# Expert stage of an audio tower: units of two widths, and result sums in alternate PSUM banks

### What is the reference?

```python
xf = layernorm(h).reshape(-1, 128)
probs = softmax(xf @ Wr + br)
vals, idx = top_k(probs, 2)
cw = (one_hot(idx, 8) * vals[..., None]).sum(axis=1)
for e in range(8):
    acc += cw[:, e:e+1] * (relu(xf @ W1[e] + b1[e]) @ W2[e] + b2[e])
return h + acc
```

### What does the change do?

A block that is full gets two wide units (256 rows) for the two experts that come first in its list, those that both of its tiles use ahead of those that one uses. What is left of a block, and the last block, is done in narrow units of one tile (128 rows), at most 29. The number of units stays 75: 30 wide ones, then 13 times two narrow and one wide, then three times one wide and one narrow. A wide unit's block is now known when the program is built, and only its expert comes from a table. Blocks are transposed in 22 of the first 29 units, where it was every second unit. The sums of a unit's two tiles share one PSUM bank, and units alternate between two banks, so that result(u) waits for the sum of unit u-2 where it waited for that of u-1. The table takes more steps on VectorE and TensorE, ahead of the first transpose. A block's store waits for a count of units taken from the order above. Of the diff the table steps are left out but for the last ones.

```diff
-NU = 2 * NB + NP - 1
 SLOTS = BLK * (NB + 1)
+NWIDE = BLK * (NB - 1)
+NNARROW = NP + 1
+NU = NWIDE + NNARROW
+WIDE_FIRST = 30
+TRIPLES = NNARROW - (NWIDE - WIDE_FIRST)
+UNITS_IN_ORDER = ([("wide", i) for i in range(WIDE_FIRST)]
+                  + [step for k in range(TRIPLES)
+                     for step in (("narrow", 2 * k), ("narrow", 2 * k + 1), ("wide", WIDE_FIRST + k))]
+                  + [step for k in range(TRIPLES, NWIDE - WIDE_FIRST)
+                     for step in (("wide", WIDE_FIRST + k), ("narrow", TRIPLES + k))])
+assert len(UNITS_IN_ORDER) == len(set(UNITS_IN_ORDER)) == NU
+TURN_AT = {4 * (t - 2) // 3: t for t in range(2, NB)}
...
+def halves_before(u):
+
+    return sum(2 if kind == "wide" else 1 for kind, _ in UNITS_IN_ORDER[:u])
+
+
+def parts(u):
+
+    return [slice(0, FC * WIDE // 2), slice(FC * WIDE // 2, FC * WIDE)] if UNITS_IN_ORDER[u][0] == "wide" \
+        else [slice(0, FC * TILE)]
...
-        YPS = [ps_norm[:, 0:D], ps_sim[:, 0:D]]
-        HALF = FC * WIDE // 2
+        YPS = [bank[:, 0:BLK * D].rearrange("p (r n) -> p r n", r=BLK) for bank in (ps_norm, ps_sim)]
...
+            for u, (kind, i) in enumerate(UNITS_IN_ORDER):
+                if kind == "wide":
+                    sp.wait_ge(table_ready, 1)
+                    sp.reg_load(expert_at, wtab[0:1, i % 2, i // 2:i // 2 + 1])
+                else:
+                    sp.wait_ge(table_ready, 2)
+                    sp.reg_load(packed, ptab[0:1, i:i + 1])
+                    sp.reg_alu(expert_at, packed, (E - 1) * D, op=ALU.bitwise_and)
                 at = sp.snap(expert_at, min_val=0, max_val=(E - 1) * D) * (2 * F // D)
                 if u >= SLOTW:
-                    sp.wait_ge(h_ps, 2 * (u - SLOTW) + 2)
+                    sp.wait_ge(h_ps, halves_before(u - SLOTW + 1))
...
-                for i in range(2):
-                    at = slice(HALF * i, HALF * i + HALF)
-                    act.wait_ge(h_ps, 2 * u + i + 1)
+                for i, at in enumerate(parts(u)):
+                    act.wait_ge(h_ps, halves_before(u) + i + 1)
                     act.activation(hhi[:, u % 3, at], HPS[u % 2][:, at], ACT.Relu).then_inc(h_high, 1)
...
+                if u in TURN_AT:
+                    t = TURN_AT[u]
+                    copy_x(t)
+                    if t + 1 < NB:
+                        split_high(t + 1)
+                    start_sum(t)
...
+            dve.wait_ge(wide_ps, 1)
+            dve.tensor_copy(etab[:, :, :], WIDE_EXPERT)
+            dve.tensor_scalar(wtab[:, :, :], WIDE_EXPERT, float(D), None, ALU.mult).then_inc(table_ready, 1)
...
+            dve.tensor_scalar(by_narrow[:, :], UPTO, 1.5, WIDE_FIRST + 1.5, ALU.mult, ALU.add)
...
+            dve.tensor_scalar(by_wide[:, 0], block_row[:, :], 2.0, 2.0, ALU.mult, ALU.add)
+            step(dve, dve.tensor_scalar(by_wide[:, 1], block_row[:, :], 6.0, 6.0 - 2 * WIDE_FIRST, ALU.mult, ALU.add))
+            step(dve, dve.tensor_tensor(by_wide[:, 0], by_wide[:, 0], by_wide[:, 1], ALU.max))
+            step(dve, dve.tensor_tensor(by_narrow[:, :], by_narrow[:, :], by_wide[:, 0], ALU.max))
...
-                i = u % 2
-                dve.reg_load(sum_at[i], vtab[0:1, u, 0:1])
-                dve.reg_load(share_at[i], vtab[0:1, u, 1:2])
-                at = dve.snap(sum_at[i], min_val=0, max_val=NB * BLK * ROWF)
-                share = dve.snap(share_at[i], min_val=CW, max_val=NB * BLK * ROWF + CW + E - 1)
-                dve.wait_ge(acc_ready, min(u // 2, NB - 1) + 1)
+                kind, i = UNITS_IN_ORDER[u]
+                if kind == "wide":
+                    dve.reg_load(share_at[u % 2], etab[0:1, i % 2, i // 2:i // 2 + 1])
+                    expert = dve.snap(share_at[u % 2], min_val=0, max_val=E - 1)
+                    dve.wait_ge(acc_ready, i // 2 + 1)
+                else:
+                    dve.reg_load(sum_at[u % 2], vtab[0:1, i, 0:1])
+                    dve.reg_load(share_at[u % 2], vtab[0:1, i, 1:2])
+                    at = dve.snap(sum_at[u % 2], min_val=0, max_val=BLK * NB * ROWF)
+                    share = dve.snap(share_at[u % 2], min_val=CW, max_val=BLK * NB * ROWF + CW + E - 1)
+                    dve.wait_ge(acc_ready, NB)
                 if u >= 1:
                     dve.wait_ge(y_acc, u)
                 dve.wait_ge(y_ps, u + 1)
-                for r in range(BLK):
-                    here = flat[:, ROWF * r:ROWF * r + (NB * BLK + 1) * ROWF]
-                    total = here[:, bass.ds(at, D)]
-                    last = dve.scalar_tensor_tensor(total, YPS[r], here[:, bass.ds(share, 1)], total,
-                                                    ALU.mult, ALU.add)
-                last.then_inc(y_acc, 1)
+                if kind == "wide":
+                    for r in range(BLK):
+                        t = BLK * (i // 2) + r
+                        ins = dve.scalar_tensor_tensor(row[:, t, 0:D], YPS[u % 2][:, r], row[:, t, CW:CW + E][:, bass.ds(expert, 1)],
+                                                       row[:, t, 0:D], ALU.mult, ALU.add)
+                else:
+                    total = flat[:, bass.ds(at, D)]
+                    ins = dve.scalar_tensor_tensor(total, YPS[u % 2][:, 0], flat[:, bass.ds(share, 1)], total,
+                                                   ALU.mult, ALU.add)
+                ins.then_inc(y_acc, 1)
...
             def hidden(u):
-                pe.reg_load(packed, ptab[0:1, u:u + 1])
-                pe.reg_alu(block_at, packed, 31, op=ALU.bitwise_and)
-                pe.reg_alu(expert_at[u % 2], packed, (E - 1) * D, op=ALU.bitwise_and)
-                x_at = pe.snap(block_at, min_val=0, max_val=NB) * (2 * WIDE)
+                kind, i = UNITS_IN_ORDER[u]
+                if kind == "wide":
+                    n = i // 2
+                    pe.reg_load(expert_at[u % 2], wtab[0:1, i % 2, n:n + 1])
+                    x_high_part, x_low_part = (xT[:, BLK * n:BLK * n + BLK, k, :] for k in range(2))
+                    cols = WIDE
+                    pe.wait_ge(x_sbuf, n + 1)
+                else:
+                    pe.reg_load(packed, ptab[0:1, i:i + 1])
+                    pe.reg_alu(tile_at, packed, 63, op=ALU.bitwise_and)
+                    pe.reg_alu(expert_at[u % 2], packed, (E - 1) * D, op=ALU.bitwise_and)
+                    x_at = pe.snap(tile_at, min_val=0, max_val=BLK * NB) * (2 * TILE)
+                    x_high_part = flat[:, bass.ds(x_at, TILE)]
+                    x_low_part = flat[:, TILE:][:, bass.ds(x_at, TILE)]
+                    cols = TILE
+                    pe.wait_ge(x_sbuf, NB)
                 pe.wait_ge(w1_in[u % SLOTW], 16 * (u // SLOTW) + 16)
-                pe.wait_ge(x_sbuf, min(u // 2, NB - 1) + 1)
                 if u >= 2:
-                    pe.wait_ge(h_low, 2 * u - 2)
-                x_high_part = flat[:, bass.ds(x_at, WIDE)]
-                x_low_part = flat[:, WIDE:][:, bass.ds(x_at, WIDE)]
+                    pe.wait_ge(h_low, halves_before(u - 1))
                 for f in range(FC):
-                    to = HPS[u % 2][:, WIDE * f:WIDE * f + WIDE]
-                    pe.matmul(to, lhsT=w1_at[:, u % SLOTW, 0, TILE * f:TILE * f + TILE], rhs=x_high_part, start=True, stop=False)
-                    pe.matmul(to, lhsT=w1_at[:, u % SLOTW, 0, TILE * f:TILE * f + TILE], rhs=x_low_part, start=False, stop=False)
-                    last = pe.matmul(to, lhsT=w1_at[:, u % SLOTW, 1, TILE * f:TILE * f + TILE], rhs=x_high_part, start=False, stop=True)
-                    if f % 2 == 1:
+                    to = HPS[u % 2][:, cols * f:cols * f + cols]
+                    if kind == "wide":
+                        to = to.rearrange("p (r n) -> p r n", r=BLK)
+                    high, low = (w1_at[:, u % SLOTW, s, TILE * f:TILE * f + TILE] for s in range(2))
+                    pe.matmul(to, lhsT=high, rhs=x_high_part, start=True, stop=False)
+                    pe.matmul(to, lhsT=high, rhs=x_low_part, start=False, stop=False)
+                    last = pe.matmul(to, lhsT=low, rhs=x_high_part, start=False, stop=True)
+                    if cols * (f + 1) in [at.stop for at in parts(u)]:
                         last.then_inc(h_ps, 1)
 
             def result(u):
                 at = pe.snap(expert_at[u % 2], min_val=0, max_val=(E - 1) * D)
-                if u >= 1:
-                    pe.wait_ge(y_acc, u)
-                for r in range(BLK):
-                    pe.matmul(YPS[r], lhsT=ones16[:, :], rhs=b2h[:, bass.ds(at, D)], start=True,
-                              stop=False)
-                for f in range(FC):
-                    if f % 2 == 0:
-                        pe.wait_ge(h_low, 2 * u + f // 2 + 1)
-                    for r in range(BLK):
-                        to = YPS[r]
-                        hi, lo = (h[:, u % 3, WIDE * f + TILE * r:WIDE * f + TILE * r + TILE] for h in (hhi, hlo))
+                kind, _ = UNITS_IN_ORDER[u]
```

(168 more changed lines are left out.)

2 lines of the change are left out of this document (1 added, 1 removed).

### What does the profiler show before the change?

How to read it: one execution, slowest core, us unless ns; L and a number is a source line. 1 busy time by engine, 2 the same in 40 slices (tenths; PEclk the granted TensorE clock), 3 DMA queues, 4 the chain that set the end, 5 groups by cost and what they waited for, 6 DMA issues and landing times.

```text
span 474.1 us, 12075 instructions
## 1 busy us (share of the span) xinstructions
PE 373.8 (79%) x3800; PEld 311.9 (66%) x3800; DVE 303.1 (64%) x928; ACT 224.9 (47%) x611; POOL 202.2 (43%) x216
## 2 busy tenths in 40 slices
PE   0579999989986871138898888898888999999992
PEld 0366676766865651017787777787777888888882
DVE  5854569898788766614656656656556666656652
ACT  1433474675776422034654655655655544444430
POOL 8997002844743566677777711111120321211110
PEclk9855575596589555556999999999999999999998
DMA  7300006234100111144444322222222322322210
GB/s 210 129 1 2 2 1 179 62 79 111 39 18 21 36 38 33 51 130 121 130 142 132 122 88 94 82 84 96 80 80 101 105 101 98 114 94 102 102 35 6
DMA packets 26231, 38.48 MB, mean 81 GB/s; under 512 B 6934, under 2 KB 11910, under 8 KB 26172
## 3 DMA queue, kind: packets, MB, share of 16 engines
q1 hardware_dynamic: 19324, 27.90, 17.4%
q0 software_dynamic: 6848, 9.81, 7.8%
HBM read 11.57 MB, written 6.41 MB: 38 GB/s over the span
## 4 chain that ended last, share of the span: by engine, by line
PE 48%; DVE 19%; ACT 14%; issue 10%; DMA 2%; POOL 2%; DVEq 2%; SPq 1%; ACTq 0%; POOLq 0%
PE ps_tok L1323 4%; ACT wqkv_sb L751 3%; PE ps_norm L1342 3%; PE ps_tok L1324 3%; DVE xhl L1048 3%; PE ps_tok L1325 3%; PE ps_sim L1347 3%; PE ps_norm L1347 3%; PE ps_sim L1342 3%; PE ps_norm L1343 3%; PE ps_sim L1343 3%; ACT xhl L730 2%; ACT big L735 2%; PE ps_tok L1242 2%; DVE row L1079 2%
## 5 line engine op out<-in xcount | busy, mean ns | idle before, releaser
L543 POOL DMA_INDIRECT out<-row x47 | 46.2, 984 | 160.0 <-DVE row L1079 134.1
L751 ACT ACTIVATE wqkv_sb<-ps_tok 128x512 f16<-128x512 f32 x74 | 44.0, 597 | 87.1 <-PE ps_tok L1325 87.1
L509 POOL DMA_INDIRECT rows<-row,pos x48 | 64.2, 1337 | 49.3 <-DVE pos L986 34.0
L1058 DVE SCALAR_TENSOR_TENSOR wg_sb<-ps_tok,wqkv_sb 128x512 f16<-128x512 f32 x74 | 47.8, 687 | 44.2 <-ACT wqkv_sb L751 44.2
L1342 PE MATMUL ps_norm<-w2h,wqkv_sb 128*128 x300 | 66.3, 221 | 0.0
L1343 PE MATMUL ps_norm<-w2h,wg_sb 128*128 x300 | 66.1, 220 | 0.0
L1342 PE MATMUL ps_sim<-w2h,wqkv_sb 128*128 x300 | 66.1, 220 | 0.0
L1343 PE MATMUL ps_sim<-w2h,wg_sb 128*128 x300 | 66.1, 220 | 0.0
L1347 PE MATMUL ps_sim<-w2l,wqkv_sb 128*128 x300 | 66.1, 220 | 0.0
L1347 PE MATMUL ps_norm<-w2l,wqkv_sb 128*128 x300 | 66.1, 220 | 0.0
L751 ACT ACTIVATE wqkv_sb<-ps_qk 128x512 f16<-128x512 f32 x76 | 45.3, 597 | 38.8 <-PE ps_qk L1325 38.7
(11 more groups left out here) (257 smaller groups left out, 964.3 us busy)
## 6 DMA issues: line engine op xcount, KB each, us to landing
wraw<-w1s SPq DMA_DIRECT2D x75, 256.0 KB, 2.4
wraw<-in_L_ffn_W SPq DMA_DIRECT2D x4, 512.0 KB, 7.9
w1row<-in_L_ffn_W SPq DMA_DIRECT2D x4, 512.0 KB, 9.0
wraw<-in_L_ffn_W SPq DMA_DIRECT2D x8, 256.0 KB, 4.6
wqkv_sb<-in_L_attn_w_qkv SPq DMA_DIRECT2D x1, 768.0 KB, 4.5
rows<-row,pos POOLq DMA_INDIRECT x48, 3.4
row<-rows,gidx POOLq DMA_INDIRECT x47, 3.1
out<-row POOLq DMA_INDIRECT x47
```

Of the source, the lines that this page charges most:

```text
L509: pool.indirect_dma_start(rows, bass.IndirectOffsetOnAxis(ap=pos[:, b, j:j + 1], axis=0), row[0:TOK, NT * b + j, :], None).then_inc(sent, 16)
L543: pool.indirect_dma_start(out_rows, bass.IndirectOffsetOnAxis(ap=row[0:n, t, DEST:DEST + 1].bitcast(U32), axis=0), row[0:n, t, 0:D], None, ...
L751: act.activation(hhi[:, u % 3, at], HPS[u % 2][:, at], ACT.Relu).then_inc(h_high, 1)
L1058: dve.scalar_tensor_tensor(hlo[:, u % 3, at], HPS[u % 2][:, at], 0.0, hhi[:, u % 3, at], ALU.max, ALU.subtract).then_inc(h_low, 1)
```

### How long did it take before?

| | us |
|---|---|
| median of three runs | 476.25 |
| the profiled execution | 475.82 |
| its span in the profile | 474.1 |
| TensorE busy | 373.8 (79%) |
| VectorE busy | 303.1 (64%) |
| ScalarE busy | 224.9 (47%) |
| GpSimd busy | 202.2 (43%) |

### What was predicted before the run?

Bound by the columns TensorE streams: from 208.8 us, wide units 136, narrow 48, transposes 6, slow start and waits 17 end near 416 us; tail 7.9, two stores 2.5 and 1.7 give about 428 us, range 414 to 442.

### What happened to the run time?

The edit saved 8.4% of the run time.

The changed kernel took 435.5 us (median of 4 runs, 433.9 to 437.56), the kernel before 476.37 us beside it: a ratio of 0.9158 (0.9119 to 0.9197), or 40.9 us less. The profiled execution took 436.5 us with a span of 434.7 us.

The account below looks back on a forecast made before the run.

Parts of the forecast that it names:

- TensorE sets the pace: Tile stage: TensorE is nearly always busy, so the columns it streams set the pace; 256-column hidden product every 0.11 us.
- The freed wait is worth 17.4 us: Result of a unit starts before the previous unit's sum is done; that wait stands for 17.4 us of TensorE's idle time.
- The first units lose about 17 us to a slow start and to new waits: Slow clock at the start and first units' waits, ScalarE serving a new block every 1.33 units: about 17 us.
- A narrow unit takes 1.65 us: 29 units of half the columns: about 1.4 us of products, 1.6 us with the gap; summed at 1.65 us, 48 us.
- The tail grows by 2.5 us: Behind the last unit: two more stores, an estimated 2.5 us, on top of a tail of 7.9 us.
- The longer table costs nothing: Some twenty short table steps on VectorE, off the path or small; it sat idle 7.9 us before its first splits.
- The path told as the way to a slower kernel: Narrow units cost as much as wide, early units 3.7 us each: about 497 us; chance of slower 0.03.

### Why was the prediction right in its number and half right in its reasons?

The main cause of the gain is the alternate PSUM banks, which free a unit's result from waiting for VectorE's sum of the unit just before it. With them alone, every unit left 256 rows wide, the kernel took 438.56 us, 37.2 us less than before, nearly all of the change's 40.9 us. The narrow units bring another 26.3 us: with their columns on TensorE put back to those of a wide unit the changed kernel took 461.75 us. The order in which blocks are transposed takes 26.4 us away: moved alone into the kernel with the alternate banks, it gave 464.98 us. One step is left, from there to the changed kernel with full columns, 3.2 us less: its first 30 units are 5.8 us shorter (110.5 against 116.3) and its tail 3.7 us longer, and no run takes this apart further. The path from before to after is then -37.2 + 26.4 - 3.2 - 26.3 = -40.3 us (40.9 us by the change's own comparison; the kernel before took 475.8 us beside the banks alone and 476.37 us beside the change). These prices hold for steps taken in this order.

- **TensorE sets the pace.** Right for wide units that nothing stops: with the alternate banks and the blocks transposed early, the last 45 units, all wide, took 125.4 us, 2.79 us each, close to the 2.75 us of their products. It was not right for the first 30 units and the narrow ones, as told below.
- **The freed wait is worth 17.4 us.** This step failed, by half. The 17.4 us of idle time read ahead of the result's products were taken for what the wait stands for, and its removal measured 37.2 us. With each result of the changed kernel waiting again for the sum of the unit just before it, that kernel took 469.31 us, 33.8 us more. The prediction allowed a wide unit 2.95 us, where it had read 3.1 before, and it needs 2.79.
- **The first units lose about 17 us to a slow start and to new waits.** Right in size, and in part by luck, since no row priced these waits: the prediction put the first 30 wide units at 30 x 2.95 us, some 5 us of transposes and 17 us of waits, 111 us, and they took 109.9 us. It was not seen that this eats the whole gain of the freed wait in these units, which took 109.4 us before and 89.8 us with the alternate banks alone. Nor was the price of serving blocks in close order understood as a loop: each hidden stage waited for ScalarE to split the last unit, copy one block and split the next, for VectorE's low half and for the transposes, 4.35 us a turn. ScalarE and VectorE were not overloaded: with the split of the next block moved to the head of the same step, nothing else changed, the kernel took 418.06 us.
- **A narrow unit takes 1.65 us.** Too little. The last 45 units took 100.4 us; with the 16 wide ones at 2.79 us, 55.8 us are left for 29, or 1.92 us each, against some 1.4 us of products. The 29 units were set 7.8 us too low in the sum, and the 16 wide ones among them 2.6 us too high, which leaves about 5 us. VectorE's register loads ahead of the sums are not the reason: moved ahead, they left the kernel at 436.96 us. The trace has TensorE wait for VectorE's low half of the unit two back, 2.2 us in nine waits from 330 to 420 us, but that this sets the pace was not tried, and the cause stays open.
- **The tail grows by 2.5 us.** It grew by 5.0 us, from 7.9 to 12.9 us after the last product. Before, the last store started 1.0 us ahead of the last product; now three stores follow that product, and the last of them starts 4.0 us after it.
- **The longer table costs nothing.** Right: the first split of hidden values came at 211.57 us, where it came at 211.35.

The sum came out 7.5 us too low because the underrated narrow units (about 5 us) and tail (2.5 us) add up to that. The underrated wait did no harm to it, because it was met by the 17 us of early losses, booked without knowing that they would undo the gain there; that is luck. The path told as the way to a slower kernel, units paced by the chain through ScalarE and VectorE at 3.7 us each, did happen in the first 30 units, which took 3.66 us each; the narrow units did not come to cost as much as wide ones.

The idle row misled in two ways. First, it was one of several that went with the wait. The waits of TensorE before, from 209 us to the last product:

```profile
PE ps_norm L1334 <- DVE row L1079: 17.4, 21, 1.1
PE ps_tok L1323 <- issue: 5.4, 21, 0.6
PE ps_tok L1323 <- DVE wg_sb L1058: 2.6, 11, 0.3
```

With three small ones these come to 28.8 us; with the banks alone all waits come to 3.9 us, so 24.9 us went. Second, matmuls are pipelined, and the row of a stalled TensorE shows less than was lost. From 260 to 300 us TensorE was busy 34.76 of 40 us before and made 450 matmuls; with the banks alone it was busy all 40 and made 560. At that rate the 110 missing ones are 7.9 us, of which 5.2 us showed as idle. Idle time of 24.9 us, enlarged by the same ratio, is an estimated 37 us, close to the 37.2 us that the run measured. The Trainium skill, "Perfetto Trace Analysis", section "Identifying the Most-Contended Engine", warns that matmul occupancy is a poor measure of how near TensorE is to its limit, for this reason, and points to the busy share of weight loads. This case agrees: in that stretch the weight loads were busy 30.47 us before and 38.09 us with the banks alone, 76% against 95%, a ratio of 0.80 like that of the matmuls made, where TensorE's busy time shows 0.87.

### What carries over to other kernels?

When one engine's next step waits for another's, look at what stands ahead of that other step in its program: the wait for a sum behind an unrelated split cost 37 us here, and letting results alternate between two banks removed it with no work taken away. Any change that packs the side work of a stage closer should be checked for a loop through the programs of several engines (here it cost 26.4 us), and work that needs nothing of the current step belongs at its head. Price a stall by matmuls per microsecond against an undisturbed stretch, not by the idle time in the row.

### What was not expected of the hardware?

The worth of halving the columns depends on how the engines around TensorE are tied: with full columns in 29 units it streamed without a stop (50.00 of 50 us busy from 350 to 400 us), and halving them, about 40 us of products, saved 26.3 us. The two parts also helped each other. The last 45 units took 145.5 us before, 126.9 us with the alternate banks alone, and 127.4 us in the changed kernel with each result waiting again for the sum of the unit just before it; with both parts they took 100.4 us. Alone each is worth 18 to 19 us there (the second has its blocks transposed earlier as well), together they are worth 45.1 us. Over the whole run the gain of the second is hidden: the kernel with the wait put back took 469.31 us, 6.5 us under the 475.8 us of the kernel before, since its first 30 units took 7.5 us more and its tail is longer.
